# Storing the inverse row sums by head, then query, in a fused transformer kernel: what it does to the time

## The chip, the cores and the metric

The kernel runs on one core of a Trainium2 chip. The metric is the time of one execution on the device in microseconds (us). A program on one core has one span (first to last instruction); the device time is that span and about 2 us around it.

## The reference, cut to what matters

The program is a chain of four layers with residuals on an input of 2 sequences of 1024 tokens by 512 features: causal attention (32 query heads of width 128 that share 8 key and value heads, rotary positions), a gated feed-forward layer whose weights are quantized to a table of 16 values and back, a block-masked linear layer, and a layer of 64 low-rank experts of which 16 are chosen by token. The change lies in the attention, in the last two of these lines:

```python
scores = jnp.einsum('bhtd,bhsd->bhts', q, k) * (1.0 / np.sqrt(HD))
scores = jnp.where(mask, scores, -jnp.inf)
att = jax.nn.softmax(scores, axis=-1)
out = jnp.einsum('bhts,bhsd->bhtd', att, v)
...
return out @ wo
```

The kernel doesn't divide the probabilities by their row sums. It multiplies the exponentials with V first (the PV product) and scales the product by the inverse of the row sum, one number for each head and query.

## The kernel before, in words

**Stages.** A first norm (to 60 us), a start of the attention (to 110 us), the attention itself (to 2195 us) with the quantization of the feed-forward weights threaded through it, and then the three other layers. All of it is written by engine, each with its own instruction stream; semaphores join them.

**Attention.** A *batch* is one pair of key/value head `kv` and sequence `b`: 16 batches of 8 tiles. A tile is 128 queries of the 4 query heads that share the key/value head (`REP` is 4). For tile `t`, PE multiplies the queries with the keys for each head (`score`, lines 692 to 698), DVE takes the row maximum (`row_max`, 1198), ACT forms the exponentials and their row sums (`exponent`, 998), PE transposes them in blocks of 128 keys (`turn_probs`, 705), ACT and DVE split each block into a high and a low part (`split_probs`, 1003 and 1208), and PE multiplies the parts with V in three products (`weigh`, through the helper `split3`, lines 85 to 87) into the bank `BANK_O`. There the product lies as head width on the partitions and 4 heads times 128 queries along the row, so that the factor of a column is the same on all 128 partitions.

**The scaling.** DVE inverts the four row sums of each query (`invert`, 1203; queries on partitions, 128 x 4). SP stores them to a small tensor in DRAM (`store_inverse`, 391), waits for that, and loads the 512 numbers back, broadcast to all 128 partitions (`load_scale_row`, 398). `scale_output` (1244) waits for the last product of the tile, for the row, and for the buffer, and writes product times row to `o_raw`. ACT and POOL split that (1010 and 545), and PE multiplies it with the output weights (`output`, also lines 85 to 87); DVE adds the result to the residual (`add_output`, 1251).

**Order.** No scheduler is at work: the order on each engine is the order of the calls in its function `batch`. After tile 1's scaling, DVE has two levels of the quantization (1287), the row maximum of tile 3, the inversion and the first split of tile 2; after tile 6's it has two splits of tile 7, two levels of the quantization, and two more splits. POOL's share at these places is the rotation of the queries (518, 525) and their low parts (534). There is one buffer for the row, and SP issues the store and the load of a tile in its one queue with the loads of weights and inputs.

Of the kernel before, what the change touches and what calls it, by code (L numbers as in the profile page):

```python
# [13 lines left out]
F32 = mybir.dt.float32  # L14
# [3 lines left out]
ALU = mybir.AluOpType  # L18
# [3 lines left out]
P = 128  # L22
# [6 lines left out]
REP = H // KV  # L29
# [208 lines left out]
def phase_attention(nc, x, ps, ident, ident_bf, causal, xT_dram, wq, wk, wv, wo, cosT, sinT, w1, w2, w3, dq1, dq2, dq3):  # L238

    with ExitStack() as ctx:  # L240
        def sb(name, shape, dt):
            return ctx.enter_context(nc.sbuf_tensor(name, shape, dt))

        def sem(name):
            return ctx.enter_context(nc.semaphore(name))
# [13 lines left out]
        probs_even, probs_odd = sb("a_probs_even", [P, REP, T - P], F32), sb("a_probs_odd", [P, REP, T], F32)  # L259
        nmax, rsum = sb("a_nmax", [P, 2, REP], F32), sb("a_rsum", [P, 2, REP], F32)  # L260
        rinv = sb("a_rinv", [P, 2, REP], F32)
        scale_row = sb("a_scale_row", [P, P, REP], F32)
        pT_hi, pT_lo = sb("a_pT_hi", [P, 2, REP * P], F32R), sb("a_pT_lo", [P, 2, REP * P], F32R)
        o_raw = sb("a_o_raw", [P, REP * P], F32)
        oT_hi, oT_lo = sb("a_oT_hi", [P, REP * P], F32R), sb("a_oT_lo", [P, REP * P], F32R)
# [27 lines left out]
        inv_done, inv_stored, row_loaded = sem("a_inv_done"), sem("a_inv_stored"), sem("a_row_loaded")  # L293
        pv_done, o_scaled, oT_hi_done, oT_ready = sem("a_pv_done"), sem("a_o_scaled"), sem("a_oT_hi_done"), sem("a_oT_ready")
# [5 lines left out]
        nf_zeroed, nf_padded = sem("q_zeroed"), sem("q_padded")  # L300
        wo_zeroed = sem("a_wo_zeroed")

        inv_dram = nc.dram_tensor("inv_scratch", (2, P, REP), F32, kind="Internal").ap()

        BANK_RING, BANK_O, BANK_U = 4, 6, 7
        TRI = [t * (t + 1) // 2 for t in range(TB + 1)]
# [1 line left out]
        def tile_no(kv, b, t):  # L308
            return B * TB * kv + TB * b + t

        def pv_no(kv, b, t, j):
            return B * TRI[TB] * kv + TRI[TB] * b + TRI[t] + j
# [48 lines left out]
        with nc.Block() as block:  # L361
            @block.sync
            def _(sp):
# [24 lines left out]

                def store_inverse(kv, b, t):
                    sp.wait_ge(inv_done, tile_no(kv, b, t) + 1)  # L390
                    sp.dma_start(inv_dram[t % 2], rinv[:, t % 2, :]).then_inc(inv_stored, 16)

                def load_scale_row(kv, b, t):

                    n = tile_no(kv, b, t)
                    sp.wait_ge(inv_stored, 16 * n + 16)
                    sp.wait_ge(o_scaled, n + 1)
                    sp.dma_start(scale_row[:, :, :].rearrange("p q r -> p (q r)"),
                                 inv_dram[t % 2].rearrange("q r -> (q r)").partition_broadcast(P)).then_inc(row_loaded, 16)

                def nf4_first(n):
                    return (((n % NG) * NF4_PACE) >> 6) * NF4_BLOCK
# [26 lines left out]
                def load_nf4_again(kv, b):  # L429
# [21 lines left out]
                    .then_inc(nf_padded, 16)  # L451
                load_x(0, -1, 6)
                store_inverse(0, -1, 8)
                load_scale_row(0, -1, 8)

                def batch(kv, b):
                    store_inverse(kv, b, 1)
                    load_scale_row(kv, b, 1)
                    load_x(kv, b, 3)
                    store_inverse(kv, b, 2)  # L460
                    load_scale_row(kv, b, 2)
                    if b == B - 1:
                        load_w_again(kv, 0)
# [722 lines left out]
            def _(v):  # L1186
# [51 lines left out]
                def scale_output(kv, b, t):  # L1238
                    n = tile_no(kv, b, t)
                    v.wait_ge(pv_done, pv_no(kv, b, t, t) + 1)  # L1240
                    v.wait_ge(row_loaded, 16 * n + 16)

                    v.wait_ge(oT_ready, n + 1)
                    nc.vector.tensor_tensor(o_raw[:, :].rearrange("p (r q) -> p r q", r=REP),
                                            ps[:, BANK_O, :].rearrange("p (r q) -> p r q", r=REP),
                                            scale_row[:, :, :].rearrange("p q r -> p r q"), ALU.mult).then_inc(o_scaled, 1)

                def add_output(kv, b, t):
                    v.wait_ge(y_full, tile_no(kv, b, t) + 2)
# [54 lines left out]
                def batch(kv, b):  # L1304
                    nf4_scale(kv, b, 0)
                    turn_cos(kv, b, 1, 1)
                    split_probs(kv, b, 0, 0)
                    row_max(kv, b, 1, 0)
                    scale_output(kv, b, 0)
                    row_max(kv, b, 1, 1)  # L1310
                    nf4_level(kv, b, 0, 0)
# [19 lines left out]
                    turn_cos(kv, b, 2, 1)  # L1331
                    row_max(kv, b, 3, 0)
                    scale_output(kv, b, 1)
                    nf4_level(kv, b, 0, 3)
                    nf4_level(kv, b, 0, 4)
# [10 lines left out]
                    nf4_level(kv, b, 0, 6)  # L1346
                    add_output(kv, b, 1)
                    scale_output(kv, b, 2)
                    split_probs(kv, b, 3, 0)
                    split_probs(kv, b, 3, 1)  # L1350
# [917 lines left out]
def program(nc, x, wq, wk, wv, wo, w1, w2, w3, weight, mask, lora_a, lora_b, router, cos, sin, out):  # L2268
    with ExitStack() as ctx:
        def sb(name, shape, dt):  # L2270
            return ctx.enter_context(nc.sbuf_tensor(name, shape, dt))

        ps = ctx.enter_context(nc.psum_tensor("ps", [P, 8, 512], F32))
        resid = sb("resid", [P, NT, D], F32)
        ident, ident_bf, causal = sb("ident", [P, P], F32), sb("ident_bf", [P, P], BF16), sb("causal", [P, P], BF16)
        xT_dram = nc.dram_tensor("xT_scratch", (NT, P, 2, D), F32, kind="Internal").ap()
        dq1 = nc.dram_tensor("dq1_scratch", (FP * D,), F32, kind="Internal").ap()
        dq2 = nc.dram_tensor("dq2_scratch", (FP * D,), F32, kind="Internal").ap()
        dq3 = nc.dram_tensor("dq3_scratch", (F * D + FP,), F32, kind="Internal").ap()
        phase_first_norm(nc, x, resid, ps, ident, ident_bf, causal, xT_dram)  # L2280
        phase_attention(nc, resid, ps, ident, ident_bf, causal, xT_dram, wq, wk, wv, wo, cos, sin,
                        w1, w2, w3, dq1, dq2, dq3)
        with ExitStack() as late:
            norm3 = RowNorm(late, nc, "n3", [(0, 2 * PER), (2 * PER, NT)])
            m_hi = late.enter_context(nc.sbuf_tensor("m_wT_hi", [P, KD, D], F32R))
            m_lo = late.enter_context(nc.sbuf_tensor("m_wT_lo", [P, KD, D], F32R))
            a_raw = late.enter_context(nc.sbuf_tensor("e_a_raw", [P, RANK // 2, D], F32))
            r_raw = late.enter_context(nc.sbuf_tensor("e_r_raw", [EXPERTS, D], F32))
            a_loaded = late.enter_context(nc.semaphore("e_a_loaded"))
            phase_ffn(nc, resid, ps, ident, dq1, dq2, dq3, weight, mask, lora_a, router, norm3, m_hi, m_lo, a_raw, r_raw, a_loaded)  # L2290
            phase_masked_and_lora(nc, resid, ps, ident, norm3, m_hi, m_lo, a_raw, r_raw, lora_b, out)
# [38 lines left out]
```

## Time and profile before

| what | us |
|---|---|
| median of 3 runs | 2905.41 (2902.58 to 2906.77) |
| the profiled execution | 2905.42 |
| its span | 2903.6 |
| PE busy | 2773.4 |
| DVE busy | 2013.3 |
| ACT busy | 1596.4 |
| POOL busy | 1092.5 |

PE is TensorE's matmuls, PEld its weight loads (beside PE), DVE is VectorE, ACT is ScalarE, POOL is GpSimd, SP is the engine that issues the DMAs. A group names line, engine, operation, tiles and shapes. In a wait, what stands behind the arrow is what the waiting instruction waited for last. A bracket at the end of a timeline's row is the engine's idle time just before it and what ended that.

### The profile page before, as it was taken

The page shows a single profiled execution, that of the slowest core. Times are in us where ns is not written, and L with a number is a line of the kernel's source. Part 1 is how long each engine was busy: PE and PEld are TensorE (multiplying, and loading weights), DVE is VectorE, ACT ScalarE, POOL GpSimd, SP SyncE. Part 2 cuts the span into 40 slices and gives each one's busy share as a digit, 9 for nine tenths or more (in the row PEclk, how much of TensorE's full clock was granted, in tenths as well). Part 3 has the DMA queues.
Part 4 walks back from the last instruction along what each step waited for, and adds up shares of the span by engine and source line. Part 5 has one row for each costly group of instructions (what it writes and reads, how often), then busy time and mean ns, then how long its engine had stood idle before and what let it go on. Part 6 is the DMA issues. An engine that isn't in the chain of part 4 may idle for free. (4 is left out here: it accounts for less than half of the span.)

```text
span 2903.6 us, 44902 instructions
## 1 busy us (share of the span) xinstructions
PE 2773.4 (96%) x16552; PEld 2402.6 (83%) x16552; DVE 2013.3 (69%) x3203; ACT 1596.4 (55%) x3243; POOL 1092.5 (38%) x878
## 2 busy tenths in 40 slices
PE   3799999999999999999999999999996999998999
PEld 2688888888888888888888888888885788886998
DVE  4377777778777777878777777777776454557544
ACT  2466666666666666666766666666664211116221
POOL 0535544554545455445535544454541000003000
PEclk9899999999999999999999999999998999999999
DMA  6212222232222223123212312232224000002000
GB/s 234 70 53 71 65 65 75 47 99 48 86 69 64 57 67 97 48 75 82 63 53 71 80 50 75 70 90 56 67 67 119 22 22 22 22 11 58 15 23 22
DMA packets 119414, 185.19 MB, mean 64 GB/s; under 512 B 26352, under 2 KB 69488, under 8 KB 119088
## 3 DMA queue, kind: packets, MB, share of 16 engines
q1 hardware_dynamic: 119216, 182.56, 22.7%
q8 instruction: 123, 2.02, 0.3%
q14 instruction: 75, 0.61, 0.1%
HBM read 160.10 MB, written 22.42 MB: 63 GB/s over the span
## 5 line engine op out<-in xcount | busy, mean ns | idle before, releaser
L1003 ACT CAST a_pT_hi<-ps 128x512 fp32r<-128x512 f32 x576 | 331.2, 587 | 330.4 <-PE ps L705 282.8
L666 PE MATMUL ps<-a_xq,a_w_hi 128*128 128x256 f32 x1568 | 450.5, 287 | 30.7 <-DMA a_xq<-xT_scratch 14.6
L667 PE MATMUL ps<-a_xq,a_w_hi 128*128 128x256 f32 x1568 | 447.5, 285 | 0.0
L668 PE MATMUL ps<-a_xq,a_w_lo 128*128 128x256 f32 x1568 | 447.4, 285 | 0.0
L1198 DVE TENSOR_REDUCE a_nmax<-ps 128x1 f32<-128x128 f32 (+7 forms) x516 | 385.0, 749 | 86.2 <-PE ps L698 79.7
L518 POOL TENSOR_TENSOR a_swapped<-a_swapped,a_sin 128x512 f32<-128x512 f32 (+1 forms) x196 | 224.6, 1146 | 557.5 <-ACT a_swapped L973 442.1
L1208 DVE TENSOR_TENSOR a_pT_lo<-ps,a_pT_hi 128x512 fp32r<-128x512 f32 x576 | 384.5, 685 | 66.1 <-ACT a_pT_hi L1003 64.3
L666 PEld LDWEIGHTS ps<-a_xq,a_w_hi 128*128 128x128 f32 x1568 | 304.0, 194 | 39.2 <-DMA a_xq<-xT_scratch 15.0
L667 PEld LDWEIGHTS ps<-a_xq,a_w_hi 128*128 128x128 f32 x1568 | 304.2, 194 | 5.1
L668 PEld LDWEIGHTS ps<-a_xq,a_w_lo 128*128 128x128 f32 x1568 | 304.4, 194 | 0.0
L697 PE MATMUL ps<-a_kT_lo,a_qT_hi 128*128 128x512 f32 (+5 forms) x772 | 302.2, 391 | 0.0
L948 ACT ACTIVATE q_sign<-q_val 128x576 bf16<-128x576 f32 x416 | 285.7, 687 | 18.7 <-DVE q_neg L1287 18.7
L545 POOL TENSOR_TENSOR a_oT_lo<-a_o_raw,a_oT_hi 128x512 fp32r<-128x512 f32 x129 | 179.0, 1388 | 290.6 <-ACT a_oT_hi L1010 290.6
L692 PE MATMUL ps<-a_kT_hi,a_qT_hi 128*128 128x512 f32 (+5 forms) x772 | 274.8, 356 | 2.9 <-ACT a_probs_even L998 2.9
L698 PE MATMUL ps<-a_kT_hi,a_qT_lo 128*128 128x512 f32 (+5 forms) x772 | 263.1, 341 | 0.0
L85 PE MATMUL ps<-a_pT_hi,a_v_hi 128*128 128x512 f32 x576 | 242.7, 421 | 14.2 <-DVE a_pT_lo L1208 14.2
L1287 DVE SCALAR_TENSOR_TENSOR q_pos<-q_sign,q_pos 128x576 f32<-128x576 bf16 x224 | 228.9, 1022 | 14.0 <-ACT q_sign L948 13.4
L86 PE MATMUL ps<-a_pT_lo,a_v_hi 128*128 128x512 f32 x576 | 227.8, 395 | 0.0
L87 PE MATMUL ps<-a_pT_hi,a_v_lo 128*128 128x512 f32 x576 | 227.3, 395 | 0.0
L998 ACT ACTIVATE a_probs_odd<-ps,a_nmax 128x256 f32<-128x256 f32 (+3 forms) x256 | 204.3, 799 | 28.3 <-DVE a_nmax L1198 27.3
L998 ACT ACTIVATE a_probs_even<-ps,a_nmax 128x128 f32<-128x128 f32 (+3 forms) x260 | 179.0, 691 | 72.0 <-DVE a_nmax L1198 71.2
L85 PE MATMUL ps<-a_wo_hi,a_oT_hi 128*128 128x512 f32 x516 | 206.2, 400 | 5.6 <-POOL a_oT_lo L545 3.2
(203 smaller groups left out, 6627.3 us busy)
## 6 DMA issues: line engine op xcount, KB each, us to landing
a_xq<-xT_scratch SPq DMA_DIRECT2D x67, 1024.0 KB, 7.0
a_scale_row<-inv_scratch SPq DMA_DIRECT2D x129, 256.0 KB, 4.5
q_raw<-in_L_ffn_w_dram SPq DMA_DIRECT2D x51, 192.0 KB, 6.8
a_w_raw<-in_L_attn_wq_dram SPq DMA_DIRECT2D x18, 512.0 KB
dq_scratch<-q_deq SPq DMA_DIRECT2D x96, 96.0 KB, 3.7
xT_scratch<-n_xT SPq DMA_DIRECT2D x16, 512.0 KB, 2.6
a_wo_raw<-in_L_attn_wo_dram SPq DMA_DIRECT2D x9, 512.0 KB, 7.0
a_w_raw<-in_L_attn_wo_dram SPq DMA_DIRECT2D x9, 512.0 KB, 6.0
```

Source lines behind the costliest of these rows:

```text
L85: pe.matmul(out, l_hi, r_hi, start=start, stop=False)
L666: pe.matmul(out, w_hi[:, u, k, cols], x_hi, start=k == 0, stop=False)
L667: pe.matmul(out, w_hi[:, u, k, cols], x_lo, start=False, stop=False)
L668: mm = pe.matmul(out, w_lo[:, u, k, cols], x_hi, start=False, stop=k == KD - 1)
L692: pe.matmul(out, qT_hi[q], kT_hi[:, keys], start=True, stop=False)
L697: pe.matmul(out, qT_hi[q], kT_lo[:, keys], start=False, stop=False)
L698: mm = pe.matmul(out, qT_lo[q], kT_hi[:, keys], start=False, stop=True)
L948: nc.scalar.activation(nf_sign[:, (half + k) % 2, :], nf_val[:, :], ACT.Sign, bias=-offset, scale=scale) \
L998: nc.scalar.activation(tile_probs(s, r), scores(s, r), ACT.Exp, bias=nmax[:, s % 2, r:r + 1], accum_out=rsum[:, s % 2, r:r + 1]).then_inc( ...
L1003: nc.scalar.copy(pT_hi[:, ring_slot(t, j), :], ps[:, ring_bank(t, j), :]).then_inc(ring_hi_done, 1)
L1198: nc.vector.tensor_reduce(nmax[:, s % 2, r:r + 1], scores(s, r), mybir.AxisListType.XY, ALU.max, negate=True).then_inc(max_done, 1)
L1208: nc.vector.tensor_tensor(pT_lo[:, m, :], ps[:, ring_bank(t, j), :], pT_hi[:, m, :].bitcast(F32), ALU.subtract).then_inc(ring_free, 1)
```

## The change

The tensor in DRAM becomes 2 x 4 x 128 (buffer, head, query) where it was 2 x 128 x 4 (buffer, query, head). The store writes the four numbers of a query to four places, 512 bytes apart; before, they lay side by side. The load is the same 2 KB for each partition, in the new order, and `scale_output` reads the row in the order in which the columns of the product stand, where it had read every fourth number. Nothing else changes: each engine has the same instructions in the same order, with the same waits.

```diff
-        scale_row = sb("a_scale_row", [P, P, REP], F32)
+        scale_row = sb("a_scale_row", [P, REP, P], F32)
...
-        inv_dram = nc.dram_tensor("inv_scratch", (2, P, REP), F32, kind="Internal").ap()
+        inv_dram = nc.dram_tensor("inv_scratch", (2, REP, P), F32, kind="Internal").ap()
...
                 def store_inverse(kv, b, t):
                     sp.wait_ge(inv_done, tile_no(kv, b, t) + 1)
-                    sp.dma_start(inv_dram[t % 2], rinv[:, t % 2, :]).then_inc(inv_stored, 16)
+                    sp.dma_start(inv_dram[t % 2].rearrange("r q -> q r"), rinv[:, t % 2, :], allow_slow_non_contiguous=True).then_inc(inv_stored, 16)
...
-                    sp.dma_start(scale_row[:, :, :].rearrange("p q r -> p (q r)"),
-                                 inv_dram[t % 2].rearrange("q r -> (q r)").partition_broadcast(P)).then_inc(row_loaded, 16)
+                    sp.dma_start(scale_row[:, :, :].rearrange("p r q -> p (r q)"),
+                                 inv_dram[t % 2].rearrange("r q -> (r q)").partition_broadcast(P)).then_inc(row_loaded, 16)
...
                     nc.vector.tensor_tensor(o_raw[:, :].rearrange("p (r q) -> p r q", r=REP),
                                             ps[:, BANK_O, :].rearrange("p (r q) -> p r q", r=REP),
-                                            scale_row[:, :, :].rearrange("p q r -> p r q"), ALU.mult).then_inc(o_scaled, 1)
+                                            scale_row[:, :, :], ALU.mult).then_inc(o_scaled, 1)
```

## Rows read from the trace of the kernel before

**Rows 1.** Busy time by stage: start:end, length, engines, clock, DMA share, GB/s.
```profile
110.00:2195.00 2085.00, 2065.95 (x13114) 1802.76 (x13113) 1602.53 (x2320) 1384.50 (x2888) 1036.01 (x824) 1.00 0.26 68
```

**Rows 2.** Waits of PE from 110 to 2195 us: total, times, longest.
```profile
PE ps L85 <- DVE a_pT_lo L1208: 14.2, 32, 0.5
```

**Rows 3.** DVE groups by shape, 110 to 2195 us: busy us, mean ns, idle before.
```profile
L1244 DVE TENSOR_TENSOR a_o_raw<-ps,a_scale_row 128x512 f32<-128x512 f32 x128 | 140.9, 1101 | 68.7 <-PE ps L87 59.1 <-DMA a_scale_row<-inv_scratch 7.7 <-issue 1.9
...
L1251 DVE TENSOR_TENSOR resid<-resid,ps 128x512 f32<-128x512 f32 x128 | 87.6, 684 | 64.0 <-PE ps L87 61.6
```

**Rows 4.** Timeline, tile 6 of a batch: start, length; DVE, ACT, POOL, then PE.
```profile
872.91 1.10 DVE L1244 TENSOR_TENSOR a_o_raw<-ps,a_scale_row 128x512 f32<-128x512 f32 x1 [0.92 <-PE ps L87]
873.91 1.29 DVE L1208 TENSOR_TENSOR a_pT_lo<-ps,a_pT_hi 128x512 fp32r<-128x512 f32 x2
875.11 3.38 DVE L1287 SCALAR_TENSOR_TENSOR q_pos<-q_sign,q_pos 128x576 f32<-128x576 bf16 x2
878.41 1.27 DVE L1208 TENSOR_TENSOR a_pT_lo<-ps,a_pT_hi 128x512 fp32r<-128x512 f32 x2
...
873.62 0.58 ACT L1003 CAST a_pT_hi<-ps 128x512 fp32r<-128x512 f32 x1
874.09 0.63 ACT L983 CAST a_qT_hi<-a_turned 128x512 fp32r<-128x512 f32 x1
...
874.80 1.30 POOL L534 TENSOR_TENSOR a_qT_lo<-a_turned,a_qT_hi 128x512 fp32r<-128x512 f32 x1 [0.90 <-ACT a_qT_hi L983]
...
878.10 0.27 PE L698 MATMUL ps<-a_kT_hi,a_qT_lo 128*128 128x128 f32 x1
878.21 0.28 PE L692 MATMUL ps<-a_kT_hi,a_qT_hi 128*128 128x128 f32 x1
...
879.14 0.50 PE L85 MATMUL ps<-a_pT_hi,a_v_hi 128*128 128x512 f32 x1 [0.36 <-DVE a_pT_lo L1208]
```

**Rows 5.** Timeline, tile 1 of a batch: DVE, POOL, then PE.
```profile
914.46 1.07 DVE L1244 TENSOR_TENSOR a_o_raw<-ps,a_scale_row 128x512 f32<-128x512 f32 x1 [0.30 <-DMA a_scale_row<-inv_scratch]
915.44 1.54 DVE L1287 SCALAR_TENSOR_TENSOR q_neg<-q_sign,q_neg 128x576 f32<-128x576 bf16 x2
...
917.59 0.66 DVE L1208 TENSOR_TENSOR a_pT_lo<-ps,a_pT_hi 128x512 fp32r<-128x512 f32 x1
...
916.75 1.39 POOL L518 TENSOR_TENSOR a_swapped<-a_swapped,a_sin 128x512 f32<-128x512 f32 x1 [6.27 <-ACT a_swapped L973]
...
921.45 0.39 PE L85 MATMUL ps<-a_pT_hi,a_v_hi 128*128 128x512 f32 x1
```

**Rows 6.** Timeline at the start of a batch: DVE, ACT, then PE.
```profile
763.78 0.69 DVE L1208 TENSOR_TENSOR a_pT_lo<-ps,a_pT_hi 128x512 fp32r<-128x512 f32 x1 [0.58 <-ACT a_pT_hi L1003]
...
763.16 0.59 ACT L1003 CAST a_pT_hi<-ps 128x512 fp32r<-128x512 f32 x1
...
764.62 0.47 PE L85 MATMUL ps<-a_pT_hi,a_v_hi 128*128 128x512 f32 x1 [0.53 <-DVE a_pT_lo L1208]
```

**Rows 7.** DMA issues: count, KB each, median us from issue to landing.
```profile
dq_scratch<-q_deq SPq DMA_DIRECT2D x96, 96.0 KB, 3.7
...
inv_scratch<-a_rinv SPq DMA_DIRECT2D x129, 2.0 KB, 1.4
```

**Rows 8.** DMA busy tenths, 40 slices of 1207.7 to 1208.1 us, store under way.
```profile
DMA  0000000000000136576434662422220100000000
```

**Rows 9.** SP's issues there, and DMA tenths, 40 slices of 1208 to 1214.
```profile
1207.02 0.32 SPq L391 DMA_DIRECT2D inv_scratch<-a_rinv  x1
1208.45 0.32 SPq L398 DMA_DIRECT2D a_scale_row<-inv_scratch  x1
...
DMA  0000000000000000344999985644205000000000
```

**Rows 10.** A weight load: its issue, and DMA tenths of 849.4 to 853.4.
```profile
849.41 0.40 SPq L380 DMA_DIRECT2D a_w_raw<-in_L_attn_wq_dram  x1
...
DMA  0000000000496918557899999999989498009999
```

## The prediction, made before the changed kernel ran

> **What bounds the kernel.** I read the stages first. The attention, where all of the change lies, lasts 2085 us of the span, and PE is busy in 2066 of them at a granted clock of 1.00 [rows 1]. DVE is busy in 1603 of them. So PE sets the time, and an edit to DVE or to a DMA counts only by the waits of PE that it ends or makes. The list of PE's waits in this stage comes next: PE waits for DVE's splitting of the transposed probabilities 32 times, 14.2 us together, at most 0.5 us at a time [rows 2]. That is two waits in each of the 16 batches, and it is about all that a faster DVE could give back.
>
> **The scaling gets shorter.** The scaling takes 1101 ns on average, 128 times [rows 3]. It reads one operand from PSUM and one from SBUF, both of 512 numbers, and writes 512 to SBUF. The residual addition has the same operands, all contiguous, and takes 684 ns [rows 3]. I take that as the new duration: 1101 - 684 = 417 ns less, 128 times, 53.4 us of DVE's busy time. As bounds: 0, if the duration has another reason than the step between the numbers, and 53.4.
>
> A rule can be held against the row here. The page "SBUF — State Buffer" of the Trainium skill, in its section "Door 1: The DMA port swizzle", gives SBUF lines of 16 bytes, a penalty for each access that goes to a new line, and four fp32 numbers as the stride that is free. The step in question is just four numbers. Read as "four is free", the rule makes the saving 0; read as "each access is on a new line", it makes a saving. The two rows above bear out the second reading, and the sum goes by the rows.
>
> What of the 53.4 us gets to PE? Each of the two waits by itself:
>
> *After tile 6's scaling* [rows 4]. DVE has no gap from the scaling at 872.91 to the split at 878.41, whose first half PE waits for at 879.14, for 0.36 us. At first sight 0.42 us less in the scaling ends this wait. But two things lie between. The second split after the scaling needs ACT's cast, which starts at 873.62 and ends at 874.20, so that split can start only at 874.23, 0.27 us sooner than now. The quantization step behind it, 0.60 us later, would then start at 874.83. It and its successor take 3.38 us together, where two such steps take 1.54 at tile 1 [rows 5]: the first of them stands still while POOL works on tensors in SBUF from 874.80 on. POOL's start comes from ACT's cast at 874.09 and doesn't move. So DVE comes 0.03 us behind POOL instead of 0.31, waits for it all the same, and the step ends when it ends now. The gain is 0, by a margin of 0.03 us. If DVE came first, PE would win the 0.36 us of idle time and 0.16 more (matmuls overlap by that in these rows: the one at 878.10 lasts 0.27, its successor starts at 878.21), 0.52 a batch.
>
> *At the start of a batch* [rows 6]. PE waits 0.53 us at 764.62 for a split that started at 763.78, after 0.58 us of idle time of DVE that ACT's cast of 763.16 ended. DVE was idle ahead of it, so a shorter scaling earlier changes nothing: 0.
>
> The last scaling of the stage has no work beside it; its 0.4 us count once.
>
> **The store gets slower.** The bytes are the same 2 KB, but the row of a query no longer lies together in DRAM: 512 pieces of 4 bytes for 128 of 16. The store lands 1.4 us after its issue [rows 7]. Its pieces occupy the DMA engines for 18 of 40 slices of 0.4 us, so 0.18 us [rows 8]. Four times the pieces at the same rate make 0.72, or 0.54 more, and an issue in the longer form takes SP 0.40 instead of 0.32 us (the weight load, which also has four pieces for each partition, against the store; [rows 9, 10]). Together 0.6 us more for each row. The trace has no store in 4-byte pieces. From below the bound is 0: no reason makes more pieces land sooner. From above I take the stores of the dequantized weights, which come three in a row, 384 pieces of far more bytes: 3.7 us to landing [rows 7], so 2.3 us more. I stay near the low end, since the store's own row is the nearest, and its pieces are small.
>
> The load itself doesn't change in size or shape, nor does SP's queue, except that all that SP issues behind a load waits 0.6 us longer for the store; the next items there, inputs and weights for later, are not waited for in the two waits above.
>
> **Where the later row is felt.** Tile 1's scaling is the one that waits for its row: 0.30 us of idle time at 914.46 [rows 5]; together such waits are 7.7 us [rows 3]. With the row 0.6 us later and the scaling 0.42 shorter, what follows on DVE starts 0.2 us later: two quantization steps, a row maximum, the inversion, and the split at 917.59, which ends at 918.25. PE needs that split only at 921.45, so 3.2 us are free. Even if POOL's rotation at 916.75 (1.39 us) gets ahead of one of the steps, there are 3.2 + 0.42 - 1.4 = 2.2 us: up to that delay of the row PE loses nothing there. In the other tiles the row is early, or PE's product comes last (59.1 us of idle time, [rows 3]).
>
> **The sum.** The profiled execution took 2905.42 us (span 2903.6), the median of the runs is 2905.41; they are one for this purpose. 2905.4 - 0 (tile 6) - 0 (start of a batch) - 0.4 (last scaling) + 0 (later row, covered by 2.2 us of room) = 2905.0.
>
> **Rivals.**
>
> A. *DVE wins the port at tile 6.* If the order of DVE and POOL turns, by those 0.03 us, 16 times 0.52 us come back: 8.3 us, 2896.7. For it: the margin is small. Against it: both starts hang on the same ACT instruction, so they will not scatter.
>
> B. *The store costs more than the room.* If it lands 2.3 us later or somewhat more, up to 3.5, tile 1's split is late by 0.1 to 1.3 us in each batch: 2 to 21 us. Should another tile's row be as late, this doubles: 2907 to 2947, with 2920 as its middle. It decides from 2.2 us on. While PE stands, nothing else on the path goes on, so the loss isn't given back.
>
> C. *The memory works through the pieces one by one.* The load's issue comes at 1208.45, as soon as the store has landed, but the DMA engines are idle until 1210.4, 1.95 us later [rows 9]; the weight load's bytes move 1.0 us after its issue [rows 10]. So something holds the first read back until 2.4 us after the store's last piece (1208.0). If that is the memory working off 128 small writes, it is 19 ns for each, and 512 take 9.6 us: 7.2 us later. Tile 1 would then lose 7.7 - 2.2 = 5.5 us in each batch, 88 us; with up to three tiles more in the same plight, 350. That gives 2993 to 3255. If it is a fixed time, it changes nothing, which the forecast supposes. The Trainium skill, "DMA: Bandwidth & Descriptors", section "Specifications", says that transfers under 512 B are done as read-modify-write. The held-back read agrees with that, but pieces of 16 bytes fall under it as well as pieces of 4.
>
> D. *The scaling stays at 1.1 us*, because the step was not the cause. The time is then that of the forecast, 0.4 us more; it counts as no change.
>
> **How the numbers follow.** A measurement of this kernel can tell about 0.2% from no change (5.8 us). Forecast and D together 0.54: nothing on PE's path moves, whether or not DVE gains. A 0.12. B 0.18. C 0.16. Faster by over 0.2% is A alone, 0.12; slower is B and C, 0.34; within 0.2% is the rest, 0.54. The likeliest case by itself spans 2900 to 2911. The range for 8 in 10 takes in A at the lower end (2896.7, so 2896) and B at the upper (2947); only C, 0.16, is left out. B's price is the least certain of these, since no row shows how late the other tiles' rows would be, and I leave it 13 us more: 2960.
>
> **What would show it.** The scaling's mean falls to 0.68 us and DVE's busy time by some 53 us; PE's waits for the splits stay at 32 and 14 us; the store's landing goes from 1.4 to about 2.0 us, and DVE's waits for the row grow from 7.7 us to under 25. A is seen if the wait of 0.36 us after tile 6 is gone, and the quantization step there takes 0.75 us. B and C are seen in PE's waits near tile 1 (and 0, 3 or 7), in DVE's wait for the row, and in the time from the store's landing to the first bytes of the load: about 1.95 us still in the forecast, several times that in C. The forecast is wrong if PE's waits in the attention change by more than 6 us either way.

## The result and the profile after

The change makes the kernel slower by more than a fifth: 3559.22 us (median of 4 runs, 3550.64 to 3567.06) against 2906.09 (4 runs, 2902.58 to 2907.19), a ratio of 1.2249 (95% interval 1.2219 to 1.228). The profiled execution has a span of 3558.9 us, 655.3 more than before.

First the page of the changed kernel: busy time by engine, and the granted clock of TensorE in 40 slices.

```profile
PE 2983.0 (84%) x16552; PEld 2559.2 (72%) x16552; DVE 1951.0 (55%) x3203; ACT 1595.5 (45%) x3243; POOL 1092.1 (31%) x878
...
PEclk9898989898998998899989888989898979999999
```

DVE has 62 us less to do than before, ACT and POOL the same. PE executes as many matmuls as before and is busy 210 us longer; its clock, which was 1.00 through the attention [rows 1], is now below 0.9 in many of the slices (digit 8). The attention now lasts until 2850 us. Its row among the windows (length, then PE, PEld, DVE, ACT, POOL, clock, DMA share, GB/s):

```profile
110.00:2850.00 2740.00, 2277.77 (x13125) 1961.10 (x13123) 1540.05 (x2320) 1383.71 (x2888) 1036.31 (x824) 0.90 0.27 52
```

Against [rows 1] the stage is 2740.00 - 2085.00 = 655 us longer, which is all of the loss. PE is idle for 462.2 us of it where it was idle for 19.1, so 443 us are waits. The other 212 us (2277.77 - 2065.95) are the same matmuls at a lower granted clock. PE's waits in that stretch (total, times, longest):

```profile
PE ps L85 <- DVE a_pT_lo L1208: 228.7, 64, 11.5
PE ps L85 <- ACT a_v_raw L978: 92.6, 23, 8.0
PE ps L666 <- issue: 69.4, 16, 5.3
PE ps L692 <- ACT a_probs_odd L998: 58.4, 13, 5.8
PE ps L85 <- POOL a_oT_lo L545: 10.2, 1, 10.2
```

Half of it is the wait for DVE's split that had 14.2 us in 32 waits [rows 2]. Of the others only one stood in the list of before:

```profile
PE ps L85 <- ACT a_v_raw L978: 2.2, 2, 2.0
```

DVE is not slow, it is late. Its group of the scaling, and the wait of SP's queue ahead of the load of the row, after and then before:

```profile
L1244 DVE TENSOR_TENSOR a_o_raw<-ps,a_scale_row 128x512 f32<-128x512 f32 x128 | 88.6, 692 | 634.6 <-DMA a_scale_row<-inv_scratch 461.1 <-issue 153.9 <-PE ps L87 19.6
```

```profile
SPq L398 <- DMA inv_scratch<-a_rinv: 1042.3, 125, 11.2
```

```profile
SPq L398 <- DMA inv_scratch<-a_rinv: 128.4, 94, 2.9
```

The scaling itself went from 1101 ns [rows 3] to 692, and the idle time ahead of it from 68.7 us to 634.6. The row comes late because its load is issued late: SP waited 128.4 us in 94 waits for the store's landing before, and waits 1042.3 us in 125 now. One tile in SP's timeline, and the DMA engines' busy tenths in 40 slices of 0.05 us from 1213.4 on:

```profile
1213.48 0.36 SPq L391 DMA_DIRECT2D inv_scratch<-a_rinv  x1
1222.52 0.33 SPq L398 DMA_DIRECT2D a_scale_row<-inv_scratch  x1
```

```profile
DMA  0000000000000000000179778710000000000000
```

The 512 pieces have left the DMA engines by 1214.8, that is 1.3 us after the issue. But SP, which waits for the store's landing, issues the load only at 1222.52, 9.04 us after the store; the last of the store's 16 completions is in the trace at 1222.50. What takes the time comes after the pieces have gone through the DMA engines; where, the trace doesn't show. Over all 129 stores the median from the store's issue to the load's is 1.89 us before and 9.37 after (the mean 2.23 and 9.98).

How this gets to PE shows at tile 1 of that batch (start, length, idle time ahead in brackets):

```profile
1164.64 0.33 SPq L398 DMA_DIRECT2D a_scale_row<-inv_scratch  x1
...
1170.65 0.69 DVE L1244 TENSOR_TENSOR a_o_raw<-ps,a_scale_row 128x512 f32<-128x512 f32 x1 [8.43 <-DMA a_scale_row<-inv_scratch]
1171.25 1.54 DVE L1287 SCALAR_TENSOR_TENSOR q_neg<-q_sign,q_neg 128x576 f32<-128x576 bf16 x2
...
1172.71 0.68 DVE L1198 TENSOR_REDUCE a_nmax<-ps 128x1 f32<-128x512 f32 x1
1173.31 0.17 DVE L1203 RECIPROCAL a_rinv<-a_rsum 128x4 f32<-128x4 f32 x1
1173.40 0.66 DVE L1208 TENSOR_TENSOR a_pT_lo<-ps,a_pT_hi 128x512 fp32r<-128x512 f32 x1
...
1174.21 0.77 PE L85 MATMUL ps<-a_pT_hi,a_v_hi 128*128 128x512 f32 x1 [4.53 <-DVE a_pT_lo L1208]
```

This is the chain that the prediction followed [rows 5]: the scaling waited 0.30 us for its row there, and 8.43 now. DVE stands in its order behind the scaling, and the split that PE needs stands behind four more instructions. The last row shows the second loss too: the matmul takes 0.77 us after PE's idle time, the same form 0.39 in [rows 5]. The windows around it (clock is the third number from the end):

```profile
1169.60:1174.20 4.60, 0.08 (x1) 0.03 (x1) 3.52 (x7) 2.07 (x5) 1.85 (x1) 0.96 0.56 227
1174.20:1176.00 1.80, 1.79 (x5) 1.40 (x6) 1.80 (x4) 1.58 (x4) 0.14 (x1) 0.50 0.14 1
1176.00:1178.00 2.00, 2.00 (x10) 1.57 (x9) 1.90 (x3) 1.25 (x3) 1.14 (x1) 0.69 0.00 0
1178.00:1180.00 2.00, 2.00 (x11) 1.58 (x10) 2.00 (x3) 1.97 (x6) 1.42 (x2) 1.00 0.00 0
```

After 4.5 us without work PE comes back at 0.50, the 1.2 GHz level, and is at 1.00 again from 1178 on.

### The profile page after: what moved, and what is told of

The parts are those of the page before. It is cut to its first block and busy times, and to the rows that moved or that the text cites. A ratio compares the mean times of both kernels' runs of the same rounds, so it can differ in the third digit from the quotient of the medians.

```text
span 3558.9 us, 44902 instructions
## 1 busy us (share of the span) xinstructions
PE 2983.0 (84%) x16552; PEld 2559.2 (72%) x16552; DVE 1951.0 (55%) x3203; ACT 1595.5 (45%) x3243; POOL 1092.1 (31%) x878
## 5 line engine op out<-in xcount | busy, mean ns | idle before, releaser
L666 PE MATMUL ps<-a_xq,a_w_hi 128*128 128x256 f32 x1568 | 473.7, 302 | 101.2 <-issue 69.4
L667 PE MATMUL ps<-a_xq,a_w_hi 128*128 128x256 f32 x1568 | 468.4, 299 | 0.0
L668 PE MATMUL ps<-a_xq,a_w_lo 128*128 128x256 f32 x1568 | 467.3, 298 | 0.0
L85 PE MATMUL ps<-a_pT_hi,a_v_hi 128*128 128x512 f32 x576 | 260.6, 452 | 228.7 <-DVE a_pT_lo L1208 228.7
L1244 DVE TENSOR_TENSOR a_o_raw<-ps,a_scale_row 128x512 f32<-128x512 f32 x128 | 88.6, 692 | 634.6 <-DMA a_scale_row<-inv_scratch 461.1
L666 PEld LDWEIGHTS ps<-a_xq,a_w_hi 128*128 128x128 f32 x1568 | 326.5, 208 | 116.2 <-issue 75.8
L692 PE MATMUL ps<-a_kT_hi,a_qT_hi 128*128 128x512 f32 (+5 forms) x772 | 285.9, 370 | 61.3 <-ACT a_probs_odd L998 58.4
L667 PEld LDWEIGHTS ps<-a_xq,a_w_hi 128*128 128x128 f32 x1568 | 326.7, 208 | 5.0
L85 PE MATMUL ps<-a_wo_hi,a_oT_hi 128*128 128x512 f32 x516 | 240.8, 467 | 102.9 <-ACT a_v_raw L978 92.6
L668 PEld LDWEIGHTS ps<-a_xq,a_w_lo 128*128 128x128 f32 x1568 | 326.1, 208 | 0.0
L85 PEld LDWEIGHTS ps<-a_pT_hi,a_v_hi 128*128 128x128 f32 x576 | 114.5, 199 | 253.5 <-issue 168.8
L1010 ACT CAST a_oT_hi<-a_o_raw 128x512 fp32r<-128x512 f32 x129 | 79.9, 620 | 458.5 <-DVE a_o_raw L1244 453.7
L1287 DVE SCALAR_TENSOR_TENSOR q_pos<-q_sign,q_pos 128x576 f32<-128x576 bf16 x224 | 240.1, 1072 | 13.9 <-ACT q_sign L948 13.4
```

What stands on the lines that cost most here:

```text
L85: pe.matmul(out, l_hi, r_hi, start=start, stop=False)
L666: pe.matmul(out, w_hi[:, u, k, cols], x_hi, start=k == 0, stop=False)
L667: pe.matmul(out, w_hi[:, u, k, cols], x_lo, start=False, stop=False)
L668: mm = pe.matmul(out, w_lo[:, u, k, cols], x_hi, start=False, stop=k == KD - 1)
L692: pe.matmul(out, qT_hi[q], kT_hi[:, keys], start=True, stop=False)
L1287: nc.vector.scalar_tensor_tensor(out=acc[:, :], in0=nf_sign[:, (half + signed(level)) % 2, :], scalar=NF4_CODE[level + 1] if positive else ...
```

## The experiments

Eleven kernels. The kernel before was run beside them on the same chips: its medians were 2903.68 us (15 runs, beside experiments 1 to 4) and 2905.24 (15 runs, beside 9 to 11), and it took 2905.69 in one run beside 5 to 8. The first and the last experiment were timed in 11 runs each; the others ran once, so what lies within 6 us of the kernel before counts as no change there.

**1. The contiguous read alone.** Store and load stay as before; only the scaling reads its row contiguously.

```diff
-  scale_row[:, :, :].rearrange("p q r -> p r q"), ALU.mult)
+  scale_row[:, :, :].rearrange("p q r -> p (q r)").rearrange("p (r q) -> p r q", r=REP), ALU.mult)
```

> The store and the load are those of before (128 pieces of 16 bytes); only the scaling reads the row contiguously, so heads and queries of the factors are mixed up in the result. All theories that put the loss on the store (M: the memory works off small pieces one by one; L: pieces that share a line of memory hold each other up; Q: the DMA engines or SP need longer for more pieces) expect the scaling at 0.69 us, about 53 us less DVE time, and a time of 2899 to 2911, no change beyond 0.2%. If DVE comes ahead of POOL at tile 6 (rival A of the prediction), 2897. A theory by which the loss comes from the shorter scaling itself expects 3500 or more.

Measured: 2904.28 us against 2903.68, ratio 0.9998 (0.9989 to 1.0007): no change. DVE's group of the scaling and PE's wait for the split:

```profile
L1244 DVE TENSOR_TENSOR a_o_raw<-ps,a_scale_row 128x512 f32<-128x512 f32 x128 | 88.4, 690 | 68.1 <-PE ps L87 59.7 <-DMA a_scale_row<-inv_scratch 6.1 <-issue 1.9
```

```profile
PE ps L85 <- DVE a_pT_lo L1208: 14.2, 32, 0.5
```

The scaling is 411 ns shorter, 128 times, and PE's row of waits is word for word that of [rows 2]. Tile 6 in the timeline:

```profile
871.95 0.69 DVE L1244 TENSOR_TENSOR a_o_raw<-ps,a_scale_row 128x512 f32<-128x512 f32 x1 [0.92 <-PE ps L87]
...
873.84 1.30 POOL L534 TENSOR_TENSOR a_qT_lo<-a_turned,a_qT_hi 128x512 fp32r<-128x512 f32 x1 [0.89 <-ACT a_qT_hi L983]
873.88 3.64 DVE L1287 SCALAR_TENSOR_TENSOR q_pos<-q_sign,q_pos 128x576 f32<-128x576 bf16 x2
```

DVE's quantization steps come 0.04 us behind POOL's start (0.31 in [rows 4]), last 0.26 us longer, and end 5.57 us after the scaling's start, where it was 5.58. So this half of the change is worth nothing in time, and the loss is in the other half, the store and the load.

**2. The new store and load alone.** DRAM and row are laid out as in the change; the scaling reads with the old step of four numbers.

```diff
-  scale_row[:, :, :], ALU.mult)
+  scale_row[:, :, :].rearrange("p r q -> p (r q)").rearrange("p (q r) -> p r q", r=REP), ALU.mult)
```

(against the changed kernel)

> The store is the changed one (512 pieces of 4 bytes) and the scaling reads the row with a step of four numbers as before, so the factors are mixed up in the result. M, L and Q expect nearly the whole loss: 3540 to 3620, SP's wait for the store at about 8.3 us for each tile as in the changed kernel. A theory by which store and scaling each carry a part expects well under 3400.

Measured: 3481.24 us. The scaling takes 1068 ns, SP waits 962.4 us for the store, and PE 199.9 us for the split. The new store and load carry the loss; experiment 9 has most of it (499 us) with the load of before. The time is some 59 us under the range expected. Why this kernel, whose scaling is longer, is 78 us below the changed one isn't settled; the time from store to load is 8.85 us (median) where it is 9.37.

**3. Half the pieces, twice as long.** The changed kernel, with the row written as 256 pieces of 8 bytes, packed.

```diff
-  sp.dma_start(inv_dram[t % 2].rearrange("r q -> q r"), rinv[:, t % 2, :], allow_slow_non_contiguous=True)
+  sp.dma_start(inv_dram[t % 2].rearrange("r q -> (r q)").rearrange("(h q e) -> q h e", h=2, e=2),
+               rinv[:, t % 2, :].rearrange("p (h e) -> p h e", e=2), allow_slow_non_contiguous=True)
```

> The store writes 256 pieces of 8 bytes (pairs of heads), the scaling reads contiguously; factors are mixed up in the result. M: the landing goes with the number of pieces, so SP's wait is about half of 8.3 us, 3.5 to 5 us, and the time lies between, 2950 to 3150. Q, where each piece costs an engine some 9 ns of packet time: SP's wait under 2 us. A threshold of size (anything under 16 bytes is slow) expects 8 us and 3500 or more.

Measured: 2918.64 us, 15 us over the kernel before; the store landed after 3.2 us (median). The time lies in none of the ranges expected. Half the pieces take away far more than half of the loss. That speaks against a cost by the piece, but two things changed at once: the number and the length. The next two kernels separate them.

**4. As many pieces, spread out.** The changed kernel, with 512 pieces of 4 bytes, each 64 bytes from the next; the load takes a row of the cosine table instead of the inverse sums.

```diff
-  inv_dram = nc.dram_tensor("inv_scratch", (2, REP, P), F32, kind="Internal").ap()
+  inv_dram = nc.dram_tensor("inv_scratch", (2, REP, P, 16), F32, kind="Internal").ap()
...
-  sp.dma_start(inv_dram[t % 2].rearrange("r q -> q r"), rinv[:, t % 2, :], ...)
+  sp.dma_start(inv_dram[t % 2, :, :, 0].rearrange("r q -> q r"), rinv[:, t % 2, :], ...)
...
-  inv_dram[t % 2].rearrange("r q -> (r q)").partition_broadcast(P))
+  cosT[0, 0:REP * P].partition_broadcast(P))
```

> 512 pieces of 4 bytes, but each written to a stretch of 64 bytes of its own (32 KB in all instead of 2 KB); the row is loaded from the first 2 KB of the cosine table, so the factors are not the inverse sums. M (count alone): SP's wait for the store stays near 8.3 us and the time at 3450 to 3600. L (pieces in one line): the wait falls to 2 us or less and the time to 2900 to 2940. Q: as M.

Measured: 2899.58 us, no change from before. The DMA issues:

```profile
inv_scratch<-a_rinv SPq DMA_DIRECT2D x129, 2.0 KB, 2.0
```

The same 512 pieces land in 2.0 us. Their number costs 2.0 - 1.4 = 0.6 us [rows 7], as much as the term of the prediction, and not 7.5. What the changed kernel does more is to put them side by side. The DMA engines see no difference: from the store's issue to the end of its last piece it is 1.29 us here and 1.28 in the changed kernel (medians over the 129 stores).

**5. Spacing between the two.** As experiment 4, with 4 numbers instead of 16 for each place, so pieces 16 bytes apart.

```diff
-  (2, REP, P, 16)
+  (2, REP, P, 4)
```

> As the kernel with 64 bytes for each piece, but 16 bytes for each: 512 pieces of 4 bytes, four of them in every 64 bytes. The row is again taken from the cosine table. If the collisions are between pieces in the same 64 bytes (L64), four pieces there cost some: landing of the store 2.5 to 5 us. If the unit is 32 bytes (L32): two pieces each, 2.2 to 3.5 us. If it is 16 bytes (L16): none, 2.0 us, as with 64 bytes for each. Time 2895 to 2990 in all three.

Measured: 2908.48 us; landing 2.8 us, PE's wait for the split 14.5 us in 33. The time is no change. The landing is 0.8 us over that of experiment 4, so pieces 16 bytes apart still hold each other up a little; that fits collisions within 64 bytes and within 32, and not within 16 alone.

**6. Few pieces, side by side.** One head's 128 numbers only, packed into 512 bytes; the rest as in experiment 4.

```diff
-  sp.dma_start(inv_dram[t % 2].rearrange("r q -> q r"), rinv[:, t % 2, :], ...)
+  sp.dma_start(inv_dram[t % 2, 0, :].unsqueeze(1), rinv[:, t % 2, 0:1], ...)
```

> Only the sums of the first head are stored: 128 pieces of 4 bytes, packed as in the changed kernel into 512 bytes; the row is taken from the cosine table. If all small writes queue up in one place (one by one, M within crowded lines), the landing is a quarter of the extra: 1.4 + 7/4, some 3.2 us. If each line works through its own 16 pieces beside the others (L, lines in parallel), the landing stays near 9 us (8 to 9), since each of the 8 lines is as crowded as the 32 were.

Measured: 3203.7 us. The DMA issues:

```profile
inv_scratch<-a_rinv SPq DMA_DIRECT2D x129, 0.5 KB, 7.4
```

As many pieces as the kernel before writes, a quarter of its bytes, and 7.4 us to landing instead of 1.4 (8 to 9 were expected if stretches work beside each other, 3.2 if one piece follows another). With experiment 4 this settles that the number of pieces is not the cause; how close they stand is. And since four heads of such pieces take 9.4 us and one takes 7.4, the four stretches of 512 bytes are worked on side by side for the most part.

**7. A packed store that nobody reads.** The kernel before, and behind each load a second store of the row in the new form to another tensor.

```diff
+  sp.dma_start(shadow_dram[t % 2].rearrange("r q -> q r"), rinv[:, t % 2, :],
+               allow_slow_non_contiguous=True).then_inc(shadow[t % 2], 16)
...
+  v.wait_ge(shadow[t % 2], 16 * (tile_no(kv, b, t) // 2))
```

The last line stands ahead of the inversion two tiles later, which overwrites the numbers; no wait of DVE in the trace was ended by it.

> The kernel before, with its own store and load, and behind each load one more store of 512 packed pieces of 4 bytes, as in the changed kernel, to a tensor that nobody reads; nobody but the inversion two tiles later waits for it. R (the loss comes from the row being late): 2900 to 2930. B (the crowded memory or the DMA rings behind it hold up the other loads): inputs, weights and rows late, 3200 or more. A sum of both: between, with the loads' landings longer than in the kernel before.

Measured: 3192.84 us. Its DMA issues, then PE's waits (its lines stand 5 to 7 lower):

```profile
a_xq<-xT_scratch SPq DMA_DIRECT2D x67, 1024.0 KB, 10.6
a_scale_row<-inv_scratch SPq DMA_DIRECT2D x129, 256.0 KB, 5.0
...
shadow_scratch<-a_rinv SPq DMA_DIRECT2D x129, 2.0 KB, 9.7
```

```profile
PE ps L697 <- ACT a_probs_odd L1003: 104.7, 15, 10.2
PE ps L85 <- ACT a_v_raw L983: 45.4, 14, 7.1
PE ps L85 <- DVE a_pT_lo L1215: 35.4, 45, 3.1
```

A store that nobody waits for at once costs 287 us, between the two ranges expected. The load of inputs takes 10.6 us to landing; before it was 7.0:

```profile
a_xq<-xT_scratch SPq DMA_DIRECT2D x67, 1024.0 KB, 7.0
```

So the packed store holds up transfers issued behind it, and those have waiters; whether in the memory or in the queues of the DMA engines, the trace doesn't tell. Raw feed-forward weights, which SP issues ahead of the packed store here, aren't held up (5.9 us, 6.8 before). The store costs in two ways: by what waits for it, and by what follows it.

**8. The lateness alone.** The kernel before, with five stores of the old form between its store and its load, each waited for by SP.

```diff
   sp.wait_ge(inv_stored, 16 * n + 16)
+  for k in range(5):
+      sp.dma_start(dummy_dram, rinv[:, t % 2, :]).then_inc(dummy, 16)
+      sp.wait_ge(dummy, 16 * (5 * n + k + 1))
```

> The kernel before, with five small stores of the old form (128 pieces of 16 bytes, to a tensor that nobody reads) one after the other between the store and the load of each row, each waited for: the row is some 7 us later, as in the changed kernel, without any crowded store. R: most of the loss comes back, 3350 to 3600. B: 2905 to 3100.

Measured: 3671.92 us, some 72 us over the range expected; the row is later than planned, too: from store to load it takes 12.25 us (median), where the changed kernel has 9.37. Other loads land as fast as before (the inputs 6.6 us). PE's waits:

```profile
PE ps L85 <- DVE a_pT_lo L1213: 279.5, 66, 8.6
PE ps L697 <- ACT a_probs_odd L1003: 116.7, 16, 9.8
PE ps L85 <- ACT a_v_raw L983: 88.3, 24, 10.1
```

They are the waits of the changed kernel again, the first two longer (228.7 and 58.4 there), the third about as long (92.6). Lateness by itself is enough for a loss of this size. It delays the row and also all that SP issues behind it; these two were not told apart.

**9. Sixteen pieces from four queries.** The layout of before, but written as two stores of 256 pieces of 4 bytes. So 64 bytes take 16 pieces as in the change, from 4 neighbouring queries instead of 16.

```diff
-  sp.dma_start(inv_dram[t % 2], rinv[:, t % 2, :]).then_inc(inv_stored, 16)
+  for h in range(2):
+      sp.dma_start(inv_dram[t % 2].rearrange("q (b a) -> q a b", a=2)[:, h, :],
+                   rinv[:, t % 2, :].rearrange("p (b a) -> p a b", a=2)[:, h, :],
+                   allow_slow_non_contiguous=True).then_inc(inv_stored, 16)
...
-  sp.wait_ge(inv_stored, 16 * n + 16)
+  sp.wait_ge(inv_stored, 32 * n + 32)
```

> The kernel before with its layout (query, then head), but the store cut into two DMAs of 256 pieces of 4 bytes each: again 512 pieces packed into 2 KB, 16 to every 64 bytes, but each 64 bytes are written by 4 neighbouring queries instead of 16. The result is that of the reference. L by number (16 pieces in 64 bytes are slow, whoever writes them): store to load 8.5 to 10 us, 3450 to 3650. L by writers (it is the many partitions, spread over several DMA engines, that collide): 2.5 to 4.5 us, of which 0.4 is the second issue, and 2905 to 2990.

Measured: 3404.69 us, under the one range by 45 us and over the other by 415. From the first store to the load it takes 8.2 us (median), and SP's wait is:

```profile
SPq L401 <- DMA inv_scratch<-a_rinv: 820.8, 128, 9.9
```

So it is mainly the number of pieces in a stretch of DRAM that counts, and not from how many partitions they come.

**10. Pieces 8 bytes apart.** As experiment 4, with 2 numbers for each place.

```diff
-  (2, REP, P, 16)
+  (2, REP, P, 2)
```

> 512 pieces of 4 bytes, 8 bytes for each (4 KB): 8 pieces to every 64 bytes from 8 neighbouring queries. The row is from the cosine table. Store to load so far by pieces in 64 bytes: 1 piece 1.9 us, 4 pieces 2.65, 8 pieces of 8 bytes 3.05, 16 pieces 9.0. If the number in 64 bytes counts: 3 to 3.8 us and 2905 to 2950. If every piece in 4 bytes within a crowded stretch of 256 bytes or more counts: 5 to 6 us and 2980 to 3150.

Measured: 2951.79 us, and the landing:

```profile
inv_scratch<-a_rinv SPq DMA_DIRECT2D x129, 2.0 KB, 4.3
```

Both lie between the two ranges expected: the time 2 us over the one by number, the 4.3 us half a microsecond over its 3 to 3.8, and both under the other. The count in 64 bytes comes nearer, and eight cost far less than sixteen.

The stores beside each other, by pieces in 64 bytes (a unit I chose for counting; that it is 64 bytes and not 32 or 128 within which pieces hold each other up, these runs don't show). "To load" is the median from the store's issue to the load's:

| kernel | pieces | in 64 B | landing, us | to load, us | time, us |
|---|---|---|---|---|---|
| 4 | 512 x 4 B | 1 | 2.0 | 2.1 | 2899.6 |
| before | 128 x 16 B | 4 | 1.4 | 1.9 | 2905.4 |
| 5 | 512 x 4 B | 4 | 2.8 | 2.8 | 2908.5 |
| 3 | 256 x 8 B | 8 | 3.2 | 3.3 | 2918.6 |
| 10 | 512 x 4 B | 8 | 4.3 | 4.3 | 2951.8 |
| 6 | 128 x 4 B | 16 | 7.4 | 7.4 | 3203.7 |
| 9 | 2 x 256 x 4 B | 16 | not listed | 8.2 | 3404.7 |
| after | 512 x 4 B | 16 | not listed | 9.4 | 3559.2 |

Kernels 4, 5, 6 and 10 load their row from a table that nothing writes, and their loads' first bytes follow the issue by 0.97 to 1.00 us (median) where it is 1.9 before; that may lower their times a little.

**11. The wait after tile 6 taken away.** The kernel before, with one split moved ahead of one quantization step on DVE.

```diff
                     nf4_level(kv, b, 1, 10)
-                    nf4_level(kv, b, 1, 11)
                     split_probs(kv, b, 7, 2)
+                    nf4_level(kv, b, 1, 11)
                     split_probs(kv, b, 7, 3)
```

> The kernel before with one exchange on DVE, after tile 6: the split of tile 7's block 2 stands ahead of the last of the two quantization steps there. It asks what the wait of PE after tile 6 is worth, which the changed kernel was to end in rival A. By the rows of before the split would be done 0.4 us before PE comes, so the wait of 0.36 us goes in each batch and 8.3 us in all: 2896 to 2899. If PE then waits as long for something behind it (the quantization steps now come later): 2903 to 2906, no change.

Measured: 2898.99 us (11 runs) against 2905.24 (15 runs), ratio 0.9978 (0.9969 to 0.9987), so 6.3 us less. PE's wait for the split:

```profile
PE ps L85 <- DVE a_pT_lo L1208: 8.4, 16, 0.5
```

Sixteen of the 32 waits are gone, and with them 5.8 us. This version is faster than both kernels. It takes by the order of two instructions what a scaling shorter by 0.41 us could not.

## Why the prediction was wrong

**The step that failed** is the store: "Together 0.6 us more for each row", with 2.3 as the upper bound. It measured 7.5 us more (1.89 to 9.37). The sum took the cost as one by the piece on the DMA engines. Spread out, 512 pieces do cost 0.6 us (experiment 4), but that the size came out is partly luck: they occupy the engines for 0.38 us (median), not the 0.72 of the sum, the issue takes 0.37 us, not 0.40, and another 0.3 us, which the sum didn't have, pass between the last piece and the landing (0.74 us for 0.43). What it missed, by far the larger part, is that small pieces side by side in DRAM hold each other up after they have gone through the DMA engines (experiments 4, 6 and 10). The upper bound failed for the same reason: the stores of the dequantized weights are near in number (384 pieces, in three stores of 128), but each of their pieces has 768 bytes (96 KB in 128), so it says nothing of 16 pieces within 64. No row of the kernel before had what mattered. Two steps behind it fell with it. "In the other tiles the row is early": DVE now waits for the row 64 times, where it was 14. And SP's queue was to change by 0.6 us alone: the inputs take 9.1 us to landing for 7.0.

The Trainium skill states in "DMA: Bandwidth & Descriptors", section "Anatomy of one DMA — SWDGE (gpsimd) path", for DMAs that GpSimd issues, that most of the fixed time is the receipt by which the target memory confirms the last byte. Of the two stores here, both issued by SP, the changed one agrees: its pieces are out after 1.3 us, and it lands just before 9.04. The store of before doesn't: its last piece is out after 1.0 of 1.4 us [rows 7, 8, 9], so the larger part lies ahead of that. The prediction's rows counted pieces on the DMA engines [rows 8], and so looked at what was to become the small part.

**Rival C** had the sign and the place: the row comes 7.2 us later by its account and 7.5 by measurement, and PE waits at tile 1 and beyond. Its mechanism didn't hold, so that the two numbers are so near is luck. It laid the delay on the number of writes, which experiments 4 and 6 exclude, and put it between the store's landing and the first bytes of the load. The delay comes ahead of the landing: the load's first bytes follow its issue by 2.7 us in the median, 1.9 before. The held-back read that spoke for C is a third thing: where the load reads a tensor that the store doesn't write, it is 0.97 us, with 512 pieces spread out (experiment 4) and with 128 packed (experiment 6). Its price, up to 3255, was also too low. It counted up to 350 us of idle time where 443 came, and nothing for the clock, which took 212 us more.

**Rival B** came near in number, with another wait. With the landing later by 1.4 us (experiment 5) the time is 3 us more than that of the kernel before run beside it, by 1.8 (experiment 3) 15 us, and by 2.9 (experiment 10) 47 us, a little over the 2907 to 2947 that B gave for 2.3 to 3.5. The room of 2.2 us holds for the split it was counted at, which PE waits 14.7 us for in experiment 3 and 17.1 in experiment 10 (14.2 before). But PE loses time elsewhere, and earlier than B had it. Its wait for ACT's line 978, in experiments 3 and 10 (2.2 before):

```profile
PE ps L85 <- ACT a_v_raw L978: 9.6, 6, 2.7
```

```profile
PE ps L85 <- ACT a_v_raw L978: 18.5, 7, 5.2
```

The prediction had no term for this wait, so B's price was near partly by luck.

**The scaling** was sized right: 692 ns forecast as 684, and rival D falls with it. It bears on the Trainium skill, too: its page "SBUF — State Buffer", section "Door 1: The DMA port swizzle", gives four fp32 numbers as the stride that is free. A step of four numbers isn't free here, it took 1101 ns against 690. That this gains nothing on PE's path was right as well (experiment 1), and the rows of tile 6 are as named: DVE 0.03 us behind POOL, measured 0.04, and the step ends when it did. Rival A falls. Its price for the wait, 8.3 us, lies within what experiment 11 measured (0.9969 to 0.9987 of 2905 us is 3.8 to 9.0 us less).

**The tests.** DVE's wait for the row (under 25 us forecast, 461 came), PE's waits and the store's landing showed the forecast wrong where the prediction had said. The test that was to set C apart, the time from the landing to the load's first bytes, looked at the wrong side of the landing.

## What to carry to other kernels

A layout that makes an engine's read contiguous has to be paid for by whoever writes it; when that is a DMA into DRAM, look at how many separate pieces fall close together, and at who waits for the landing, before counting what the engine saves. A cost is bounded by rows only if they share the property that could matter; a store of long pieces bounds nothing for a store of short ones. And a few microseconds of lateness, once PE waits for them, are paid at PE twice: as idle time, and as slower matmuls after it.

## What the runs showed of the hardware that was not expected

Pieces of 4 bytes side by side in DRAM land far later than they leave the DMA engines. With 512 pieces it is 2.1 us from store to load at one in 64 bytes, 2.8 at four, 4.3 at eight and 9.4 at sixteen; what lies above the 2.1 (0.7, 2.2 and 7.3 us) grows faster than their number in a stretch. Stretches are worked on side by side for the most part: 128 such pieces take 7.4 us, 512 take 9.4.

Transfers issued behind such a store are slower, though the store moves only 2 KB: the input load went from 7.0 to 10.6 us (experiment 7), and the raw feed-forward weights, which SP issues behind the store, from 6.8 to 14.0 in the changed kernel.
